# Three VectorE jobs on the weights, placed later in the last visits of a graph network's first layer

**Profiler page.** How to read it: one execution, slowest core, us unless ns; L and a number is a source line. 1 busy time by engine, 2 the same in 40 slices (tenths; PEclk the granted TensorE clock), 3 DMA queues, 4 the chain that set the end, 5 groups by cost and what they waited for, 6 DMA issues and landing times.

```text
span 1443.0 us, 31283 instructions
## 1 busy us (share of the span) xinstructions
PE 1338.5 (93%) x13653; PEld 837.9 (58%) x13653; DVE 582.3 (40%) x1081; ACT 513.5 (36%) x848; POOL 564.3 (39%) x562
## 2 busy tenths in 40 slices
PE   1398999999998999999999999999999999999997
PEld 0276777787776887664444444444447754444445
DVE  5977787677879752220111112011102211121223
ACT  4796888787876873420000000000000510000001
POOL 3423242405051000005666666666661026666640
PEclk9999999999999999999999999999999999999999
DMA  6244554445454541456666666666651788888983
GB/s 165 98 163 143 199 198 177 161 156 210 183 213 184 189 173 28 168 172 219 209 209 213 231 227 226 221 224 207 210 184 56 223 288 301 304 312 306 314 303 99
DMA packets 91988, 291.14 MB, mean 202 GB/s; under 512 B 17538, under 2 KB 53012, under 8 KB 88612
## 3 DMA queue, kind: packets, MB, share of 16 engines
q1 hardware_dynamic: 63596, 228.73, 44.6%
q0 software_dynamic: 21824, 55.44, 12.2%
q10 hardware_dynamic: 6424, 4.88, 1.1%
HBM read 197.78 MB, written 91.22 MB: 200 GB/s over the span
## 4 chain that ended last, share of the span: by engine, by line
PE 72%; issue 10%; DMA 6%; POOL 5%; DVE 4%; ACT 2%; another core or an unknown queue 0%; DVEq 0%; ACTq 0%; SPq 0%; POOLq 0%
PE cells L1644 32%; PE bank L1217 13%; PE bank L1644 6%; PE cells L1209 5%; POOL hots L542 4%; PE cells L1710 3%; DMA hots<-table,src_i 3%; PE cells L1250 2%; PE cells L1647 2%; PE cells L1722 2%; DMA rows_i<-in_dst_rows_dram,row_i 1%; PE bank L1897 1%; DVE hots L903 1%; PE cells L1897 1%; PE bank L1223 1%
## 5 line engine op out<-in xcount | busy, mean ns | idle before, releaser
L1644 PE MATMUL cells<-ring,parts 128*128 128x500 f16 (+1 forms) x2548 | 643.8, 374 | 0.0
L542 POOL DMA_INDIRECT hots<-table,src_i x444 | 421.5, 949 | 458.7 <-DMA table<-parts 219.5
L1644 PEld LDWEIGHTS cells<-ring,parts 128*128 128x128 f16 (+1 forms) x2548 | 239.3, 96 | 285.4 <-issue 20.7
L678 ACT CAST ring<-cells 128x980 f16<-128x980 f32 (+1 forms) x325 | 329.8, 1064 | 81.3 <-PE cells L1209 71.5
L1217 PE MATMUL bank<-ring,parts 128*128 128x250 f16 (+1 forms) x2450 | 299.3, 273 | 6.5 <-DVE agm L912 4.7
L903 DVE TENSOR_TENSOR hots<-iotas,tab 128x980 f16<-128x980 f16 (+3 forms) x262 | 248.7, 1000 | 24.1 <-PE cells L1209 18.7
L1217 PEld LDWEIGHTS bank<-ring,parts 128*128 128x128 f16 (+1 forms) x2450 | 228.1, 98 | 38.9 <-issue 8.3
L1644 PE MATMUL bank<-ring,parts 128*128 128x500 f16 (+1 forms) x490 | 182.5, 372 | 0.0
L749 ACT ACTIVATE agmg<-cells,isp 128x124 f32<-128x124 f32 x16 | 5.8, 366 | 454.7 <-PE cells L1259 454.7
L1209 PE MATMUL cells<-hots 64*128 64x49 f16 x4670 | 96.1, 186 | 40.8 <-DVE hots L903 28.4
L1209 PEld LDWEIGHTS cells<-hots 64*128 64x128 f16 x4670 | 76.1, 95 | 77.4 <-issue 41.8
(11 more groups left out here) (211 smaller groups left out, 1041.7 us busy)
## 6 DMA issues: line engine op xcount, KB each, us to landing
ring<-c_blocks SPq DMA_DIRECT2D x120, 750.0 KB
c_blocks<-ring SPq DMA_DIRECT2D x25, 3062.5 KB
ring<-c_blocks SPq DMA_DIRECT2D x40, 812.5 KB
rcb<-rc_row SPq DMA_DIRECT2D x69, 125.0 KB
hots<-table,src_i POOLq DMA_INDIRECT x444
Z<-in_x_dram SPq DMA_DIRECT2D x4, 768.0 KB, 7.3
table<-parts SPq DMA_DIRECT2D x2, 1536.0 KB
table<-parts ACTq DMA_DIRECT2D x2, 1536.0 KB
```

What stands on the lines that cost most here:

```text
L542: pool.indirect_dma_start(out=got[layer][:, 5 * (r % NGOT) + i, :], out_offset=None, in_=tables[layer], in_offset=bass.IndirectOffsetOnAxi ...
L678: act.copy(blk[c % 2][:, :, :].rearrange("p a (d g) -> p a d g", d=GD)[:, :, :, GPS * i:GPS * i + n], cells[t % NCELL][:, :, 0:n * NA].rea ...
L1644: ins = pe.matmul(bank[b][:, 0:2 * BD].rearrange("p (s d) -> p s d", s=2), lhs, ring[0:r, :, BD * a:BD * a + BD], start=(a, part) == (0, 0 ...
```

**Old kernel.**

| | us |
|---|---|
| median of 3 runs | 1442.6 (1440.07 to 1443.94) |
| the profiled execution | 1444.8 |
| its span | 1443.0 |
| PE busy in it | 1338.5 (93%) |
| VectorE (DVE) busy in it | 582.3 (40%) |
| PE idle before the sums (L1217) | 6.5, of it 4.7 for DVE's reading of the bank (L912) |
| PE idle before the cells (L1209) | 40.8, of it 28.4 for DVE's hot matrices (L903) |

**Task.**

```python
def _mean_agg(x, src, dst, n):
    msg_sum = jax.ops.segment_sum(x[src], dst, num_segments=n)
    cnt = jax.ops.segment_sum(jnp.ones((src.shape[0], 1), x.dtype), dst, num_segments=n)
    return msg_sum / jnp.maximum(cnt, 1.0)

def _sage_conv(x, src, dst, Wl, bl, Wr):
    return _mean_agg(x, src, dst, x.shape[0]) @ Wl.T + bl + x @ Wr.T

h = _sage_conv(x, src, dst, Wl0, bl0, Wr0)      # 128 -> 256
h = relu(_batch_norm(h, gamma0, beta0))
h = _sage_conv(h, src, dst, Wl1, bl1, Wr1)      # 256 -> 256
h = relu(_batch_norm(h, gamma1, beta1))
h = _sage_conv(h, src, dst, Wl2, bl2, Wr2)      # 256 -> 128
out = x_in + log_softmax(h)
```

**Modification.** Within `dve_layer0`, VectorE's program order alone changes. `dve_norms(1)`, on the weights of layer 2, moves from step 3 to step 5 of visit NB-4 = 21, and so from ahead of that visit's `dve_hot` and `dve_mean` at step 4 to behind them. `dve_spread(1)` moves from step 9 of visit 22 to step 0 of visit 23, and `dve_spread(2)` from step 9 of visit 23 to step 0 of visit 24, each four steps later. No operation is added, removed or resized, and the other engines' programs are as before.

```diff
                     elif (c, i) == (NB - 5, 10):
                         dve_absolute(1, own)
-                    elif (c, i) == (NB - 4, 3):
+                    elif (c, i) == (NB - 4, 5):
                         dve_norms(1, own)
                     elif (c, i) == (NB - 4, 8):
                         dve_absolute(2, own)
-                    elif (c, i) == (NB - 3, 9):
+                    elif (c, i) == (NB - 2, 0):
                         dve_spread(1, own)
-                    elif (c, i) == (NB - 2, 9):
+                    elif (c, i) == (NB - 1, 0):
                         dve_spread(2, own)
```

**Effect.** New time over old: 0.9963, so close to no change.

| | before | after |
|---|---|---|
| median, us | 1443.56 (1440.07 to 1448.32, 20 runs) | 1437.88 (1434.20 to 1443.76, 20 runs) |
| ratio | | 0.9963, 95% interval 0.9954 to 0.9973 |
| span of the profiled execution, us | 1443.0 | 1436.2 |
| mean granted clock of TensorE over that execution | 0.992 | 0.996 |

The kernel is faster by 0.37%, about 5.3 us (0.0037 x 1443.6; the interval allows 3.9 to 6.6 us). The forecast was 1439.7 us, a gain of 3 us or 0.2%.

A forecast was written before the change was run, and what follows sets the result against it. TensorE was taken to set the pace in the last visits of layer 0, where only its own waits count. Sum: 1442.6 - 3.0 = 1439.6 us; predicted 1439.7 us, range 1437.3 to 1442.2.

The forecast's parts named there:

- That the norms held back the reading, and the reading held back TensorE: Visit 21, layer 0: dve_norms(1), 3.07 us, stands ahead of VectorE's reading of the sums, so TensorE waits 2.99 us.
- That this is worth 3.0 us: Visit 21: with the norms behind the reading, nearly all of TensorE's 2.99 us wait goes, taking 3.0 us off the time.
- a microsecond either way in layers 1 and 2: Layers 1 and 2 may move a microsecond either way through their transfers.
- That moving the two spreads neither gains nor costs: End of layer 0: VectorE's 2.66 us idle was free; results still come some 3 us ahead of TensorE's products; worth nothing.
- That no new wait of TensorE would come from the later norms: After visit 21's reading: norms delay the next hot matrices, but VectorE leads by more than one pair of steps.

**Why the forecast of 3 us was right on the wait and short on the time.**

The main cause: TensorE no longer stands 2.99 us in visit 21 for VectorE's reading of the sums (the bank that the matmuls of L1217 add up in), and no longer runs at half its clock behind that wait. In the profiles visit 21 fell from 22.20 to 17.58 us. With the norms moved alone, and both spreads left, the kernel took 0.9971 of the time (0.9956 to 0.9985); with the spreads moved alone it took 0.9998 (0.9987 to 1.0010).

- **That the norms held back the reading, and the reading held back TensorE: right.** The forecast was that the reading would end 0.22 us ahead of TensorE's cells (458.31 against 458.53 in the old trace's time). It ended at 456.25, the cells at 456.47, and the sums started at 456.41, without a wait.
- **That this is worth 3.0 us: too small, and the step that failed.** The term was read off the wait alone. The row of that wait had the rest in it: its 15 sums are given with 3.28 us, where 15 such sums take 1.79 us. The granted clock there is 0.50 for 3.3 us. The term should have been 2.99 + 1.49, about 4.5 us, or 1438.1 us from the median of 1442.6 that was known, which is 0.31%, where the forecast had 0.2%. Measured were 5.3 us, 3.9 to 6.6. That the median of 1437.88 us still fell inside the forecast range of 1437.3 to 1442.2 us is owed to the width of the range: the forecast had no mechanism that gives back more than the 3.0 us but a microsecond either way in layers 1 and 2.
- That the clock price hangs on the wait, and is not a property of these sums, is shown by changing its length: with 1.29 us of the norms put behind the reading, TensorE waited 1.70 us, kept a clock of 1.00, did the sums in 1.77 us, and the kernel took 0.9979 of the time (0.9967 to 0.9990). It gained 3.0 us for 1.3 us less wait. The mean granted clock over its ten executions was 0.9947, against 0.9933 over 35 of the kernel before.
- The Trainium skill, "TensorE: Matmul & The Clock Gate", section "What's actually happening", says that full speed is what recent activity releases, and that the slower state is the default one. This case's traces agree: 1.00 while busy, 0.50 behind the waits of 2.99, 3.00 and 4.79 us, and 1.00 again after about 3.4, 5.8 and 4.7 us of work.
- **That moving the two spreads neither gains nor costs: right.** VectorE's idle time ahead of the first one (2.66 us) had no wait of TensorE behind it. It turned into 2.54 us of idle time ahead of a hot matrix. The results of the first came 3.4 us before the products that need them (488.18 and 491.57), those of the second 4.1 us (505.74 and 509.79), against "some 3 us" in the forecast.
- **That no new wait of TensorE would come from the later norms: right within 0.2 us.** The hot matrices behind them were there in time. In visit 22 of the changed kernel the reading ended at about the time that TensorE's cells did (474.05 and 474.06), and the sums began 0.14 us later.
- **Open:** in its profiled execution the changed kernel lost 1.1 us again in visit 22 (19.84 us against 18.72), 0.86 of it in a gap with no releaser in the profile. With the norms moved alone that gap is 0.20 us. Whether it belongs to the spreads' new place or to that one execution wasn't tried. Rests of 1.1 to 1.5 us with no releaser stand elsewhere in the profiles of both kernels. Nor is it settled whether the measured 5.3 us hold more than the 4.6 us of visit 21: the difference is inside the interval, and the clock price itself was 1.6, 2.6 and 2.1 us in the three profiles that had it. Two things on record could hold the rest. The kernel before was itself 1.5 us faster in a second set of 35 runs (1442.05 us), while the kernel with the norms moved alone had the median of the changed one (1437.91 and 1437.88 us). And at the end of layer 0, 14 matmuls of L1849 took 3.00, 2.36 and 2.84 us in the three profiles whose clock fell in visit 21, and 1.67 us in each of the three others; that is one execution each, and that the second fall belongs to the first is not shown.

**What to carry to other kernels.**

When a wait of TensorE is about to go, don't price it by its idle time alone: compare the length of the first matmuls behind it with the same group elsewhere, and read the granted clock of that stretch. Here the price of a 3.0 us wait was 4.6 us in one profile and 5.6 us in another, and that of a 1.7 us wait 1.7 us in the one profile that had it, so that cutting a wait in part can give back more than what was cut. Don't make a limit of these lengths: the clock of the same kernels also fell behind rows of much shorter rests (next section). Idle time of VectorE ahead of a job counts only if TensorE waits behind it: moving the two spreads, which had 2.66 and 2.24 us of it ahead of them, changed nothing.

**What the runs showed of the hardware.**

The fall of the clock was not expected inside an engine's stream that is 93% busy, but behind one wait of 2.99 us it came. How long it lasts varies from one execution to the next: behind a wait of 3 us, TensorE was at 0.50 for 3.4 us in one profile and for some 2.4 us longer in another (0.66 over the following 3.6 us).

The length of one wait does not decide it. In the kernel before, the last of four rests of 0.47 to 0.50 us was followed by the slow sums at 276.33 us (2.55 us for 15, granted clock 0.66 over that stretch). In the changed kernel the same rests, 0.45 to 0.49 us each, were followed by sums at full speed (1.78 us):

```profile
273.88 0.23 PE L1209 MATMUL cells<-parts 64*128 64x49 f16 x4 [0.48 <-issue]
274.61 0.23 PE L1209 MATMUL cells<-parts 64*128 64x49 f16 x4 [0.50 <-issue]
275.31 0.26 PE L1209 MATMUL cells<-parts 64*128 64x49 f16 x5 [0.47 <-issue]
276.07 0.33 PE L1209 MATMUL cells<-parts 64*128 64x49 f16 x11 [0.50 <-issue]
```

So falls of the clock come and go at places that the change does not touch, and a difference between two single profiles can hold one of them. The length of a group is also the surer sign. Behind a wait of 6.12 us near the start of the kernel before, 15 such sums took 3.33 us (67.74 us), as long as at half speed, while the profile's clock reads 1.00 for that stretch. While TensorE waited, the granted clock was still 1.00 for the 2.99 us before the slow sums in one profile, and 0.83 and 0.78 over the wait in two others, so that a stretch of waiting read by itself does not tell what the work behind it will get.
